# A graph and transformer kernel: output by token blocks, last head by halves, a regrouped last aggregation, iota pairs on ScalarE

## The chip, the cores and the metric

The kernel runs on one core of a Trainium2 chip. A core has five engines, each with its own instruction stream, which meet only at semaphores: TensorE (PE: matmuls and transposes, its weight loads are listed apart as PEld), VectorE (DVE), ScalarE (ACT), GpSimd (POOL) and SyncE (SP, which here only issues DMAs). The metric is the device time of one execution in microseconds (us). Before the change it is 685.41 us, the median of 3 runs (685.24 to 685.48).

## The reference, cut to what matters

256 tokens of 768 features go through a two-layer graph attention block and a four-layer transformer, each behind a layer norm and each with a residual.

```
x = x + gnn(layernorm(x), src, dst)        # 8192 edges
    h = elu(gat_layer(h, W1, 8 heads)); out = gat_layer(h, W2, 1 head)
x = x + ffn(layernorm(x))                  # 4 layers, MoE in layers 1 and 3
    return t5_layer_norm(h, ln_f)          # ln_f * h * rsqrt(mean(h*h) + 1e-6)
gat_layer: h = x @ W;  e = leaky_relu(h.a_s[src] + h.a_d[dst])
           alpha = exp(e - max) / sum over the edges into dst
           out[dst] = sum of alpha * h[src], + b
```

The graph layer is computed densely: a 256 x 256 table of edge counts, made of one-hot rows of `src` and `dst`, stands for the edge list. Every product with a weight is done in three matmuls, high x high, high x low and low x high, with a number's high part rounded to the fast fp32r format and the low part the rest.

## The kernel before, in words

Tokens lie on 128 partitions in two blocks (`tok` 0 and 1). A row of 768 features is worked in two halves of 384 columns, so a product has four groups g = 0 to 3, with `half, tok = divmod(g, 2)`, each in a PSUM bank of its own. Weights come in slabs of 128 x 2304 through a ring of four slots: SP loads a slab, ScalarE rounds it to `w_hi`, VectorE subtracts to get `w_lo` (semaphore `lo_ready`), TensorE uses both (`slab_used`). There is no planner: each engine's order is that of the written code, and semaphores hold it back.

Five places matter for the change.

The start. TensorE runs 40 matmuls of zeros to fill the time, one of them replaced by a matmul that spreads the row 0..255 over the partitions (`iota_full`). VectorE takes the statistics of x, converts the indices and the iota row into pairs of bf16 (`index_pairs`, line 881), normalises x (lines 783 to 786), makes the first two tables of one-hot rows (`one_hots`, line 888; `count_edges`, line 1448, multiplies them), and then the low parts of the turned activations (`act_low`) and of the first slab (lines 901 and 905). TensorE turns the normalised x (`turn_half`), and ScalarE copies that to `act_hi`.

Head 0 of the eight heads. Per head, the aggregation (`aggregate`, line 1397) fills PSUM; `elu_all` runs as a hand-over between ScalarE (bias, exp, high part) and VectorE (min, top, low part); `alphas` multiplies the features of the next head by the two attention vectors; `row_spread` on ScalarE spreads the result for TensorE. `alphas(1, 1, 1)` (line 932) stands ahead of VectorE's loop over heads and so ahead of `elu_all(0)`. TensorE's `features` for head i + 2 starts its third group only after ScalarE's `h_copy(i + 2, 0)` has emptied the bank, and that copy stands behind `elu_all(i)`.

The last features. `second_features` (line 1414) adds the last head's product in the order of groups 0, 2, 1, 3, with `last_row(0)` between; group 2 needs the second half's slab. ScalarE copies the groups to `h_nat` (all but group 3 before it), and VectorE multiplies token by token (lines 976 to 997): four reductions for token 0, a spread row for TensorE, then token 1. `keep_busy` (line 1289) is a run of TensorE fill. In a trace one fp32 matmul leaves two records.

The last aggregation. Scores to weights on VectorE, exp on ScalarE, then TensorE turns the weights of both destination blocks (line 1513), and only then aggregates four groups (line 1522). VectorE scales each group, adds the residual and takes its statistics (lines 1032 to 1042).

The end. TensorE's last group g = 3 is added to `res`, ScalarE squares and sums it, VectorE and GpSimd make one reciprocal root for both tokens, and VectorE does two passes over 768 columns per token (lines 1275 and 1277) ahead of one DMA per token (line 349).

## Time and profile before

| | before |
|---|---|
| median of the runs | 685.41 us |
| the profiled execution | 684.37 us |
| its span on the core | 682.7 us |
| TensorE busy in the span | 664.6 us (97%) |
| VectorE busy | 495.7 us (73%) |
| ScalarE busy | 389.7 us (57%) |
| granted TensorE clock, mean | 0.997 of full speed |

The span is what the profile covers; 1.67 us of the profiled execution lie outside it. A busy share is taken over the whole span, so an engine that waits at one place only is not found by it. The timeline is the better view here: it lists instructions by start, with the idle time ahead of one and what ended it. Rows with a count (x3) fold equal neighbours.

### The profile page before, as it was taken

Reading aid. Unit: us, or ns where it says so; the run is one execution under the profiler, and the core shown is the slowest. Engines: PE = TensorE matmul, PEld = TensorE weight load, DVE = VectorE, ACT = ScalarE, POOL = GpSimd, SP = SyncE. Lnnn points to the kernel's source line nnn. Section 1 sums busy time; section 2 is a strip of 40 time slices with the busy share of each in tenths; the row PEclk is TensorE's granted clock in tenths of the full one; section 3 lists DMA queues with packets and bytes.
Section 4 is the critical chain, followed back from the end, with each engine's and each line's share of the span. In section 5 each row is a group of like instructions: output and inputs, shape, how many; then the busy total and the mean of one; then the engine's idle time right before and its main releaser. Section 6 shows DMA issues by size and latency. Waiting matters only on the chain.

```text
span 682.7 us, 11425 instructions
## 1 busy us (share of the span) xinstructions
PE 664.6 (97%) x4322; PEld 611.1 (90%) x4322; DVE 495.7 (73%) x1185; ACT 389.7 (57%) x708; POOL 16.5 (2%) x31
## 2 busy tenths in 40 slices
PE   8999999999999999999999999999999999999994
PEld 6898999999999998888888988899988889888894
DVE  7987859587786877778773786559697637865493
ACT  4344654647474656156574775567675747756561
POOL 1000000000000000020000000000000000000000
PEclk9999999999999999999999999999999999999998
DMA  8734445372635334265521335203664222452001
GB/s 343 276 125 177 142 183 209 125 270 110 254 124 200 139 116 171 108 207 204 189 90 71 112 135 191 87 10 132 228 228 163 116 70 89 147 201 88 1 1 46
DMA packets 15121, 100.29 MB, mean 147 GB/s; under 512 B 2485, under 2 KB 2658, under 8 KB 5986
## 3 DMA queue, kind: packets, MB, share of 16 engines
q1 hardware_dynamic: 12032, 89.18, 36.3%
q0 software_dynamic: 1936, 9.86, 3.8%
q10 hardware_dynamic: 1106, 0.61, 0.4%
q8 instruction: 31, 0.51, 0.3%
q14 instruction: 16, 0.13, 0.1%
HBM read 98.83 MB, written 0.81 MB: 146 GB/s over the span
## 4 chain that ended last, share of the span: by engine, by line
issue 58%; PE 26%; DVE 10%; ACT 4%; POOL 1%; DMA 1%; ACTq 0%; SPq 0%; POOLq 0%; DVEq 0%
PE bank L1285 6%; PE bank L1287 6%; PE bank L1286 6%; PE bank L1409 4%; DVE w_lo L738 2%; PE bank L1454 1%; ACT w_hi L413 1%; ACT elu L464 1%; POOL rs_out L363 1%; PE bank L1309 1%; PE bank L1306 1%; PE bank L1304 1%; ACT elu L469 1%; DVE prod L797 1%; DMA res<-in_x 1%
## 5 line engine op out<-in xcount | busy, mean ns | idle before, releaser
L738 DVE TENSOR_TENSOR w_lo<-raw,w_hi 128x2304 fp32r<-128x2304 f32 (+3 forms) x61 | 146.9, 2411 | 20.1 <-ACT w_hi L413 17.9
L413 ACT ACTIVATE w_hi<-raw 128x2304 fp32r<-128x2304 f32 (+3 forms) x77 | 154.8, 2031 | 7.7 <-PE bank L1309 7.4
L1285 PE MATMUL bank<-w_hi,act_hi 128*128 128x384 f32 x306 | 106.3, 348 | 4.3 <-DVE w_lo L738 1.5
L1287 PE MATMUL bank<-w_hi,act_lo 128*128 128x384 f32 x306 | 102.5, 335 | 0.0
L1286 PE MATMUL bank<-w_lo,act_hi 128*128 128x384 f32 x306 | 102.4, 335 | 0.0
L1285 PE MATMUL bank<-act_hi,w_hi 128*128 128x256 f32 x336 | 99.0, 295 | 0.0
L1286 PE MATMUL bank<-act_lo,w_hi 128*128 128x256 f32 x336 | 94.9, 282 | 0.0
L1287 PE MATMUL bank<-act_hi,w_lo 128*128 128x256 f32 x336 | 94.8, 282 | 0.0
L1285 PEld LDWEIGHTS bank<-act_hi,w_hi 128*128 128x128 f32 x336 | 64.0, 191 | 7.1 <-issue 5.7
L607 ACT ACTIVATE prob<-prob,nmax 128x256 f32<-128x256 f32 x96 | 47.7, 498 | 39.4 <-DVE nmax L1070 39.2
L1285 PEld LDWEIGHTS bank<-w_hi,act_hi 128*128 128x128 f32 x306 | 57.5, 188 | 9.8 <-issue 4.0
L1286 PEld LDWEIGHTS bank<-act_lo,w_hi 128*128 128x128 f32 x336 | 64.2, 191 | 0.0
L1287 PEld LDWEIGHTS bank<-act_hi,w_lo 128*128 128x128 f32 x336 | 64.1, 191 | 0.0
L1286 PEld LDWEIGHTS bank<-w_lo,act_hi 128*128 128x128 f32 x306 | 57.5, 188 | 0.2
L1287 PEld LDWEIGHTS bank<-w_hi,act_lo 128*128 128x128 f32 x306 | 57.4, 188 | 0.0
L1304 PE MATMUL bank<-w_hi,hid_hi 128*128 128x384 f32 x162 | 56.0, 346 | 0.0
L1306 PE MATMUL bank<-w_lo,hid_hi 128*128 128x384 f32 x162 | 54.3, 335 | 0.0
L1285 PE MATMUL bank<-w_hi,hid_hi 128*128 128x384 f32 x150 | 50.8, 339 | 0.0
L1287 PE MATMUL bank<-w_hi,hid_lo 128*128 128x384 f32 x150 | 50.2, 335 | 0.0
L1286 PE MATMUL bank<-w_lo,hid_hi 128*128 128x384 f32 x150 | 50.1, 334 | 0.0
L1070 DVE CUSTOM_DVE_ANT_0 prob<-bank,bias 128x256 f32<-128x256 f32 x96 | 35.1, 420 | 12.8 <-issue 12.8
L750 DVE TENSOR_TENSOR w_lo<-raw,w_hi 128x1152 fp32r<-128x1152 f32 x32 | 43.3, 1352 | 1.0
(200 smaller groups left out, 1201.5 us busy)
## 6 DMA issues: line engine op xcount, KB each, us to landing
raw<-in_slabs SPq DMA_DIRECT2D x71, 1152.0 KB, 5.1
av<-in_avec POOLq DMA_DIRECT2D x8, 768.0 KB, 4.5
bias<-dist_dram POOLq DMA_DIRECT2D x1, 2304.0 KB, 9.9
raw<-in_slabs SPq DMA_DIRECT2D x2, 672.0 KB, 4.2
raw<-in_slabs SPq DMA_DIRECT2D x2, 576.0 KB, 6.9
res<-in_x SPq DMA_DIRECT2D x2, 384.0 KB, 3.5
av<-in_a POOLq DMA_DIRECT2D x1, 768.0 KB, 4.5
out<-v_nat SPq DMA_DIRECT2D x2, 384.0 KB, 2.3
```

The lines of the kernel that those rows point to most:

```text
L363: nc.gpsimd.tensor_tensor(rs_out[:, :], rs_in[:, :], minus_half[:, :], ALU.pow)\
L413: nc.scalar.activation(w_hi[0:rows, r, 0:n], raw[0:rows, r, 0:n], ACT.Copy)\
L607: nc.scalar.activation(prob[:, b, qb, :], prob[:, b, qb, :], ACT.Exp, scale=-1.0, bias=nmax[:, b, qb:qb + 1], accum_out=psums[:, b, qb:qb ...
L738: nc.vector.tensor_tensor(w_lo[0:rows, r, 0:n], raw[0:rows, r, 0:n], w_hi[0:rows, r, 0:n].bitcast(F32), ALU.subtract)\
L750: ins = nc.vector.tensor_tensor(w_lo[:, r, at], raw[:, r, at], w_hi[:, r, at].bitcast(F32), ALU.subtract)
L1070: ins = nc.vector.tensor_tensor_reduce(out=prob[:, b, qb, :], in0=halves(SCORE_BANK + hd % 2)[:, qb, :], in1=bias[:, hd, back], scale=-1.0 ...
L1285: nc.tensor.matmul(to, a_hi, b_hi, start=start, stop=False)
L1286: nc.tensor.matmul(to, a_hi, b_lo, start=False, stop=False)
L1287: return nc.tensor.matmul(to, a_lo, b_hi, start=False, stop=stop)
L1304: nc.tensor.matmul(to, a_hi[:, c, tok], part(w_hi, r, c, 0, HALF), start=start and c == 0, stop=False)
L1306: nc.tensor.matmul(to, a_hi[:, c, tok], part(w_lo, r, c, 0, HALF), start=False, stop=False)
L1409: last = nc.tensor.matmul(halves(banks[p])[:, c, :], h_nat[:, buf, s, (2 * p + c) * P:(2 * p + c + 1) * P], gpT[:, buf, s, :], start=s == ...
```

## The change

1. Start: ScalarE makes the iota pairs from PSUM. VectorE makes the first one-hot table between the statistics and the normalisation, and TensorE multiplies it ahead of turning x.
2. Head 0: VectorE does the first `elu_min` ahead of `alphas(1, 1, 1)`; ScalarE does `row_spread(1)` after the second bias, for which head 0 and 1 are peeled from its loop. VectorE's loop over heads is written out.
3. Last head: the groups run 0, 1, 2, 3 on TensorE, ScalarE's copies and VectorE's reductions. The two `last_row` calls both stand behind; the fill is 4, then 8 matmuls and 8 more of 64 columns (before: 5 and 13).
4. Last aggregation: only destination block 0 is turned ahead of its first group; block 1 is turned between the two groups of block 0. The last group is split in two of 192 columns, so there are five pieces instead of four, the fifth in bank 7.
5. End: each group is multiplied by the final norm's weight as soon as it is added, into the space of the attention bias. The reciprocal root is taken per token, token 0's ahead of TensorE's last group. One pass over each half then multiplies by it and adds `x1`, and each half has its DMA.

```
-            for b in range(NB):
-                sp.wait_ge(final_ready, b + 1)
-                sp.dma_start(ov[:, b, :], final[:, b, :]).then_inc(out_stored, 16)
+                for half in range(2):
+                    sp.wait_ge(final_ready, 2 * b + half + 1)
+                    sp.dma_start(ov[:, b, cols(half)], final[:, b, cols(half)]).then_inc(out_stored, 16)
...
+            act.wait_ge(iota_full, 1)
+            nc.scalar.activation(iota_b[:, :, :], bank[6][:, 0:N].unsqueeze(2).to_broadcast([P, N, 2]), ACT.Copy)\
+                .then_inc(iota_ready, 1)
...
-            with act.Fori(0, (GH - 2) // 2) as it:
+            def head_pair(it, first=False):
...
+                    if first and u == 0:
+                        elu_all(i, between=lambda: row_spread(1))
+                    else:
+                        elu_all(i, second=lambda: row_spread(i + 1))
...
-            for g in (0, 2, 1, 3):
+            for g in range(4):
...
+                own.link(nc.vector.tensor_copy(idx_b[:, :, :], idx_i[:, :, :].rearrange("p e c -> p c e")))
+                dve.wait_ge(iota_ready, 1)
+                one_hots(0)
...
-            alphas(1, 1, 1)
-            def head_pair(it, last=False):
...
+                    elu_all(i, between=(lambda: alphas(1, 1, 1)) if i == 0 else None)
...
-            with own.loop(0, GH // 2 - 2, 2 * (2 + 2 + 3)) as it:
-                head_pair(it)
-            head_pair(GH // 2 - 2, last=True)
+            for it in range(GH // 2 - 1):
+                head_pair(it, it == GH // 2 - 2)
...
+            n = 0
             for tok in range(NB):
+                for piece in range(2 + tok):
+                    n += 1
+                    first = piece * HALF if piece < 2 else HALF + HALF // 2
+                    width = HALF if not (tok and piece) else HALF // 2
+                    at = slice(first, first + width)
+                    dve.wait_ge(agg2_full, n)
+                    own.link(nc.vector.scalar_tensor_tensor(x1[:, tok, at], bank[(2 * piece + tok, 7)[piece // 2]][:, 0:width],
+                                                            grec[:, tok:tok + 1], res[:, tok, at], ALU.mult, ALU.add))
+                    ins = nc.vector.bn_stats(stats[:, tok, piece, :], x1[:, tok, at])
...
+            def last_add(g, full, value):
+                half, tok = divmod(g, 2)
+                t = res[:, tok, cols(half)]
+                dve.wait_ge(full, value)
+                nc.vector.tensor_tensor(t, bank[g][:, 0:HALF], t, ALU.add).then_inc(res_ready, 1)
+                dve.wait_ge(res_ready, 8 * L + g + 1)
+                nc.vector.tensor_tensor(weighted[:, g, :], t, lnf_sb[:, cols(half)], ALU.mult).then_inc(weighted_full, 1)
...
+            def last_out(tok):
+                dve.wait_ge(rstd_ready if tok else rstd0_ready, 2 * L + 3 if tok else 2)
+                dve.wait_ge(weighted_full, 3 + tok)
+                for half in range(2):
+                    nc.vector.scalar_tensor_tensor(final[:, tok, cols(half)], weighted[:, 2 * half + tok, :],
+                                                   rs_out[:, tok:tok + 1], x1[:, tok, cols(half)],
+                                                   ALU.mult, ALU.add).then_inc(final_ready, 1)
...
-            count_edges(0, 2)
+            count_edges(0, 1)
+            for half in range(2):
+                pe.wait_ge(nx_ready, 2 * half + 2)
+                turn_half(0, half, h_nat[:, 0])
+            count_edges(1, 2)
...
-            keep_busy(5)
+            last_row(0)
+            keep_busy(4)
             last_row(1)
-            keep_busy(13)
-            for d in range(NB):
+            keep_busy(8)
+            for _ in range(8):
+                nc.tensor.matmul(halves(6)[:, 0, 0:DK], ident[:, :], ident[:, 0:DK], start=True, stop=True)
...
+            last_turn(0)
             keep_busy(1)
             pe.wait_ge(h_ready, GH * 4 + 4)
+            pe.wait_ge(gpT_ready, GH + 1)
+            last_aggregate(0, cols(0), bank[0][:, 0:HALF])
+            last_turn(1)
+            last_aggregate(0, cols(1), bank[2][:, 0:HALF])
+            pe.wait_ge(gpT_ready, GH + 2)
+            last_aggregate(1, cols(0), bank[1][:, 0:HALF])
+            for q in range(2):
+                last_aggregate(1, slice(HALF + q * HALF // 2, HALF + (q + 1) * HALF // 2), bank[3 + 4 * q][:, 0:HALF // 2])
```

How the instructions stand on an engine, first TensorE at the start, before and then after. L1443 and L1490 are the matmuls of zeros, L1343 and L1390 the turns of x, L1454 and L1498 the edge counts.

```order
3 L1441 MATMUL bank<-iota,srcrow 128x256
4 L1443 MATMUL bank<-zeros 128x256 x24
5 L1343 MATMUL bank<-ident,h_nat 128x128 x12
6 L1454 MATMUL bank<-elu 128x256 x16
7 L1285 MATMUL bank<-w_hi,act_hi 128x384
```

```order
3 L1488 MATMUL bank<-iota,srcrow 128x256
4 L1490 MATMUL bank<-zeros 128x256 x24
5 L1498 MATMUL bank<-elu 128x256 x8
6 L1390 MATMUL bank<-ident,h_nat 128x128 x12
7 L1498 MATMUL bank<-elu 128x256 x8
8 L1332 MATMUL bank<-w_hi,act_hi 128x384
```

Eight edge-count matmuls have moved ahead of the twelve turns. Next, TensorE from the last group of the last head to the end of the last aggregation, before and after. `srcrow` rows are `last_row`, `ident` alone is fill, `e_sb` rows turn the weights, `gpT` rows aggregate.

```order
897 L1287 MATMUL bank<-w_hi,act_lo 128x384
898 L1292 MATMUL bank<-ident 128x128 x5
899 L1385 MATMUL bank<-ident,srcrow 128x128
900 L1292 MATMUL bank<-ident 128x128 x13
901 L1513 MATMUL bank<-ident,e_sb 128x128 x4
902 L1292 MATMUL bank<-ident 128x128
903 L1522 MATMUL bank<-h_nat,gpT 128x384 x8
```

```order
897 L1334 MATMUL bank<-w_hi,act_lo 128x384
898 L1432 MATMUL bank<-ident,srcrow 128x128
899 L1339 MATMUL bank<-ident 128x128 x4
900 L1432 MATMUL bank<-ident,srcrow 128x128
901 L1339 MATMUL bank<-ident 128x128 x8
902 L1559 MATMUL bank<-ident 128x64 x8
903 L1565 MATMUL bank<-ident,e_sb 128x128 x2
904 L1339 MATMUL bank<-ident 128x128
905 L1572 MATMUL bank<-h_nat,gpT 128x384 x2
906 L1565 MATMUL bank<-ident,e_sb 128x128 x2
907 L1572 MATMUL bank<-h_nat,gpT 128x384 x4
908 L1572 MATMUL bank<-h_nat,gpT 128x192 x4
```

Both `last_row` calls now follow the last group, the second turn stands inside the aggregation, and its last group is in two pieces. Last, VectorE at the end of the program, before and after; `bias` is the space that holds the weighted features.

```order
974 L738 TENSOR_TENSOR w_lo<-raw,w_hi 128x2304
975 L1102 TENSOR_TENSOR res<-bank,res 128x384 x4
976 L1054 TENSOR_TENSOR ssq<-ssq 128x2
977 L1055 TENSOR_SCALAR rs_in<-ssq 128x2
978 L1275 SCALAR_TENSOR_TENSOR v_nat<-res,rs_out,lnf_sb 128x768
979 L1277 TENSOR_TENSOR v_nat<-v_nat,x 128x768
980 L1275 SCALAR_TENSOR_TENSOR v_nat<-res,rs_out,lnf_sb 128x768
981 L1277 TENSOR_TENSOR v_nat<-v_nat,x 128x768
```

```order
1023 L1297 TENSOR_TENSOR res<-bank,res 128x384
1024 L1299 TENSOR_TENSOR bias<-res,lnf_sb 128x384
1025 L1304 TENSOR_TENSOR ssq<-ssq 128x1
1026 L1305 TENSOR_SCALAR rs_in<-ssq 128x1
1027 L1313 SCALAR_TENSOR_TENSOR v_nat<-bias,rs_out,x 128x384 x2
1028 L1297 TENSOR_TENSOR res<-bank,res 128x384
1029 L1299 TENSOR_TENSOR bias<-res,lnf_sb 128x384
1030 L1304 TENSOR_TENSOR ssq<-ssq 128x1
1031 L1305 TENSOR_SCALAR rs_in<-ssq 128x1
1032 L1313 SCALAR_TENSOR_TENSOR v_nat<-bias,rs_out,x 128x384 x2
```

The norm and output of token 0 (rows 1025 to 1027) now stand ahead of the last group's addition (row 1028), and four passes over 768 columns have become four over 384, two of them behind that addition.

## Rows read from the trace of the kernel before

**Rows 1.** The page: busy time per engine, and TensorE's granted clock in 40 slices.
```profile
PE 664.6 (97%) x4322; PEld 611.1 (90%) x4322; DVE 495.7 (73%) x1185; ACT 389.7 (57%) x708; POOL 16.5 (2%) x31
PEclk9999999999999999999999999999999999999998
```

**Rows 2.** Timeline of PE, rows with idle time: start us, us, engine, line, operation, [idle before].
```profile
68.44 0.44 PE L1285 MATMUL bank<-w_hi,act_hi 128*128 128x384 f32 x1 [1.17 <-ACT h_nat L438]
...
270.23 0.44 PE L1285 MATMUL bank<-w_hi,act_hi 128*128 128x384 f32 x1 [1.54 <-DVE w_lo L738]
...
285.70 0.44 PE L1513 MATMUL bank<-ident,e_sb 128*128 128x128 f32 x2 [0.92 <-DVE gsum L1018]
```

**Rows 3.** Timeline of the end, 673 us to the last output.
```profile
673.62 0.56 DVE L1102 TENSOR_TENSOR res<-bank,res 128x384 f32<-128x384 f32 x1 [3.12 <-PE bank L1287]
...
674.86 0.16 DVE L1054 TENSOR_TENSOR ssq<-ssq 128x2 f32<-128x2 f32 x1 [0.68 <-ACT v_nat L495]
...
675.30 0.69 POOL L363 TENSOR_TENSOR rs_out<-rs_in,minus_half 128x2 f32<-128x2 f32 x1 [30.00 <-DVE rs_in L1055]
676.03 1.02 DVE L1275 SCALAR_TENSOR_TENSOR v_nat<-res,rs_out,lnf_sb 128x768 f32<-128x768 f32 x1 [0.80 <-POOL rs_out L363]
...
678.07 2.26 SPq L349 DMA_DIRECT2D out<-v_nat  x2
679.00 0.96 DVE L1277 TENSOR_TENSOR v_nat<-v_nat,x 128x768 f32<-128x768 f32 x1
```

**Rows 4.** DMA view of 674 to 683 us: GB/s in 40 slices, issues with KB and landing.
```profile
GB/s 0 0 0 0 0 0 0 0 0 0 0 0 0 0 0 0 0 0 0 0 0 96 396 369 396 410 82 0 0 0 273 369 396 423 287 0 0 0 0 0
...
out<-v_nat SPq DMA_DIRECT2D x2, 384.0 KB, 2.3
```

**Rows 5.** Timeline of the last head, PE and DVE.
```profile
267.48 1.21 PE L1309 MATMUL bank<-w_hi,act_lo 128*128 128x384 f32 x6
...
274.43 0.55 DVE L987 CUSTOM_DVE_ANT_0 prod<-h_nat,av 128x384 f32<-128x384 f32 x1
...
276.79 0.16 DVE L996 TENSOR_TENSOR alpha<-apart 128x1 f32<-128x1 f32 x1
...
280.04 0.55 DVE L987 CUSTOM_DVE_ANT_0 prod<-bank,av 128x384 f32<-128x384 f32 x1 [1.67 <-issue]
...
281.15 3.07 PE L1292 MATMUL bank<-ident 128*128 128x128 f32 x26
```

**Rows 6.** Timeline of the last aggregation, PE and DVE.
```profile
286.20 5.33 PE L1522 MATMUL bank<-h_nat,gpT 128*128 128x384 f32 x16
...
287.79 0.62 DVE L1035 SCALAR_TENSOR_TENSOR x<-bank,grec,res 128x384 f32<-128x384 f32 x1 [1.73 <-PE bank L1522]
...
292.90 0.21 DVE L1040 BATCH_NORM_AGGREGATE mv<-stats 128x2 f32<-128x12 f32 x1
```

**Rows 7.** Timeline around head 0's elu, DVE and ACT.
```profile
57.50 0.84 ACT L464 ACTIVATE elu<-bank,b_sb 128x256 f32<-128x256 f32 x2 [1.82 <-PE bank L1409]
...
59.98 0.43 DVE L847 TENSOR_SCALAR elu<-elu 128x512 f32<-128x512 f32 x1
61.83 0.43 DVE L847 TENSOR_SCALAR elu<-elu 128x512 f32<-128x512 f32 x1 [1.43 <-ACT elu L464]
...
67.92 0.47 ACT L438 ACTIVATE h_nat<-bank 128x384 f32<-128x384 f32 x1
```

**Rows 8.** Timeline of the start, PE, DVE and ACT.
```profile
8.90 1.47 PE L1343 MATMUL bank<-ident,h_nat 128*128 128x128 f32 x12
9.25 2.35 DVE L892 TENSOR_TENSOR elu<-iota_b,idx_b 128x2048 bf16<-128x2048 bf16 x2
...
10.30 1.17 ACT L526 ACTIVATE w_hi<-raw 128x1152 fp32r<-128x1152 f32 x1
10.53 2.21 PE L1454 MATMUL bank<-elu 128*128 128x256 bf16 x16 [0.15 <-DVE elu L892]
...
12.52 1.35 DVE L901 TENSOR_TENSOR w_lo<-raw,w_hi 128x1152 fp32r<-128x1152 f32 x1
```

More of the change, by code:

```diff
@@ L393, in _ @@
             power(3)
[L394 to L397 removed]
+            for m in range(2, 2 * L + 1):
+                power(m + 2)
+            pool.wait_ge(var0_ready, 2)
+            nc.gpsimd.tensor_tensor(rs_out[:, 0:1], rs_in[:, 0:1], minus_half[:, 0:1], ALU.pow)\
+                .then_inc(rstd0_ready, 1)
+            pool.wait_ge(rs_ready, 2 * L + 3)
+            nc.gpsimd.tensor_tensor(rs_out[:, 1:2], rs_in[:, 1:2], minus_half[:, 1:2], ALU.pow)\
+                .then_inc(rstd_ready, 1)
         @block.scalar
@@ L570, in _ @@
                     graph_pT(i + 1, 1 - u)
+            head_pair(0, first=True)
+            with act.Fori(1, (GH - 2) // 2) as it:
+                head_pair(it)
             row_spread(GH - 1)
@@ L1281, in _ @@
+            last = L // 2 - 1
+            last_add(0, out_part, last * 5 + 4)
+            last_add(1, slab_used, pair_slab(last, W2_POS + 1))
+            last_add(2, out_part, last * 5 + 5)
+            last_norm(0)
+            last_out(0)
+            last_add(3, slab_used, pair_slab(last, WO_POS[1] + 1))
+            last_norm(1)
+            last_out(1)
         @block.tensor
@@ L1414, in second_features @@
             def second_features(i, rnd, r, last_head=False, between=None, hi=hid_hi, lo=hid_lo, late=None):
-                for g in (0, 2, 1, 3) if last_head else range(4):
+                for g in range(4):
                     half, tok = divmod(g, 2)
@@ L1444, in _ @@
             pe.wait_ge(ident_loaded, 16)
-            for half in range(2):
-                pe.wait_ge(nx_ready, 2 * half + 2)
-                turn_half(0, half, h_nat[:, 0])
             def count_edges(first, end):
```

107 lines of the change are left out of this document (46 added, 61 removed).

## The prediction

> **What bounds the kernel.** I read the page first, then the idle times of TensorE in the timeline, then the start, the middle hand-over and the end instruction by instruction. On the page the reader sees TensorE busy 97% at a clock that stays granted in full until its work is over [rows 1]. So time goes only where TensorE idles, where it runs fill that waits for others, or after its last matmul. The timeline of TensorE shows three such gaps: 1.17 us in head 0, 1.54 in the last head, 0.92 at the last turn of weights [rows 2]. A fourth place is the start, where its first product waits for VectorE's first `w_lo`. After its last group come 9 us without any matmul: VectorE adds that group at 673.62 and the span ends at 682.7 [rows 3]. The five parts of the change sit on these five places. From 68.44 to 268.69 and through the four layers TensorE has no other gap over 0.25 us, so a shift made early is carried to the end whole. I work from the largest part down, in the clock of the profiled execution: its 684.37 us are a 682.7 us span and 1.67 us around it, and it lies 1.04 us below the median of 685.41. I take the sum off both alike.
>
> **The end.** Before, behind the last addition at 673.62: ScalarE's square, the sum at 674.86, the root on GpSimd at 675.30, then at 676.03 the first of four passes of 768 columns at 0.96 to 1.02 us, the last ending at 679.96, and the DMA of token 1 landing 2.3 us later [rows 3, 4]. After: up to 676.03 nothing is taken away for token 1 (the added multiplication by the weight, some 0.56 us like the addition, starts at 674.2 and runs beside the square, done before 674.86). Then two passes of 384 columns. Half of 1.02 is 0.51, and a pass of that width with a PSUM operand takes 0.62 [rows 6]; I take 0.53, which ends them at 677.1 instead of 679.96: 2.86 less (2.7 with 0.62).
> Token 0's tail must fit ahead of group 3's addition. VectorE idles 3.12 us there, 3.68 with group 2's own addition of 0.56. The tail needs 676.03 - 673.62 = 2.41 plus two passes, 3.5 us. It fits by 0.2; if it misses by 0.3, the end is 0.3 later.
> The DMA: 384 KB move at 369 to 410 GB/s, about 1.0 us of the 2.3 [rows 4]. Half the bytes should move in 0.5, so land in 1.8. The first half is issued half a microsecond earlier and so is just out of the way. That is 0.5 less, bounds 0 (a half lands in 2.3 as a whole did) and 0.6. SP's issues are longer by nothing that is waited for. End: -3.35, from -2.4 to -3.5.
>
> A rule speaks against this last step. The view of bytes shows the whole output at 396 GB/s in both bursts [rows 4], that is, a transfer of this size is not slow here. The Trainium skill (DMA: Bandwidth & Descriptors, Bandwidth, Measured) asks for DMAs of 1 MiB or more and lists 0.95 us of DMA time for 64 KB against 6.15 for 1 MB. Between these two, 192 KB would take an estimated 1.6 us instead of 0.5, the second half behind the first, and the end would give only some 1.1. Its table is for loads that GpSimd issues; the row is a store from SP, and I follow the row.
>
> **The last head.** Group 0's last six matmuls start at 267.48 and follow each other at (1.21 - 0.34) / 5 = 0.174, so TensorE is free at 268.52 [rows 5]. It then waits until 270.23 for the second half's `w_lo` [rows 2]. In the new order group 1 comes there, which needs only the first half: its 18 matmuls are 3.13 us, so group 2 starts at 271.65, 1.4 us after its slab is ready. The 54 matmuls of the three groups took VectorE's view from 270.23 to 280.04 before, 9.81 us [rows 2, 5]. Begun at 268.52, and without the restart (0.1) and the row turn between them (0.1), they give VectorE group 3 at about 278.1. Is VectorE free? Before, four reductions, a spread row and the sum ran from 274.43 to 276.95 [rows 5]; two reductions more, at 0.55 and a short wait for their own sum, make 278.1. A tie, so -1.9. If only the visible wait goes, it is -1.54; if the new order costs VectorE a wait for ScalarE's copies too, -1.4. The fill behind shrinks from 5 to 4 and stays covered: 8 records at 0.118 (26 took 3.07 [rows 5]) are 0.94, against about 0.9 until VectorE's second spread row. Ahead of the turn, 16 records of 0.118 and 16 of 64 columns must fit in the 3.2 us that VectorE needs. The trace has no such width: bounds 0.06 (half) and 0.118, together 2.8 to 3.8. At the upper end the turn is 0.5 late, of which about 0.3 is hidden by ScalarE, whose copy waits for the second exp. I take 0.07 and no delay.
>
> **The last aggregation.** The first group no longer waits for the second turn (286.20, 0.92 idle ahead of it [rows 2, 6]) and can start once ScalarE has copied block 0's weights, about 285.5. That is 0.7 sooner. But VectorE sets the end: from 287.79 it works almost without a pause until 292.90, some 1.2 us per group, while TensorE delivers one in 5.33 / 4 = 1.33 [rows 6]. The second group now comes behind the moved turn (0.3), at 285.5 + 1.33 + 0.3 + the 1.59 from a group's start to VectorE = 288.7, some 0.3 sooner than before. Splitting the last group costs that back: two additions and two statistics instead of one each, so two fixed parts more of 0.16 (an addition takes 0.56 at 384 columns and 0.96 at 768 [rows 3]). Together +0.05; bounds -0.7 (all of the earlier start) and +0.6 (none of it, and the upper fill above).
>
> **Head 0.** TensorE waits 1.17 us at 68.44 for ScalarE's copy at 67.92 [rows 2, 7], which stands behind the elu. The elu's first min runs at 59.98, right behind the alphas, though its input is ready at 57.50 + 0.84 = 58.34; the second waits 1.43 us and starts at 61.83 [rows 7]. After: min at 58.38, the alphas behind it (four reductions and a sum, 2.25 us), the second min at about 60.98, 0.85 sooner, and the spread row between hides behind the wait for it. The copy comes at 67.07, and 0.3 us of the gap stay. -0.85. Bounds 0 (the alphas, now inside the hand-over, take back what the min gives) and -1.17, the whole gap. The written-out loops save register instructions on engines that are not waited for: nothing; if a longer code stalled its fetch, that would show on VectorE, which is busy 73% and has the slack.
>
> **The start.** The conversion taken from VectorE is worth 0.68 to it, but the one-hot table of 1.17 (two in 2.35 [rows 8]) now precedes the normalisation, and eight edge-count matmuls precede the turns. Turns start at 8.90 + 0.92 = 9.8 (sixteen such matmuls take 2.21 with a pause [rows 8]). ScalarE's copies and first slab half follow them: 10.30 becomes 11.2, its end 12.4. VectorE, which started the first `w_lo` at 12.52 [rows 8] because it was busy itself, can now start at 12.45. TensorE's first product, behind it at 13.9, thus keeps its time: -0.1. Bounds -0.6 (VectorE's own saving, were nothing else late) and +0.9 (the whole delay of the turns).
>
> **Sum.** -3.35 - 1.9 + 0.05 - 0.85 - 0.1 = -6.15. The profiled execution would be 684.37 - 6.15 = 678.2, the median 685.41 - 6.15 = 679.3.
>
> **Rivals.**
> 1. Small stores are slow, the rule above: the end gives 1.1, the sum is -3.9, time 681.5. For it: no transfer of 192 KB is in the trace. Against: 396 GB/s in rows 4.
> 2. The start turns into a new wait: ScalarE's copies come 0.9 late and carry through. Sum -5.15, time 680.3. For it: ScalarE has less than 0.1 to spare in my count. Against: its steps are all in the rows.
> 3. Gaps move instead of closing: in head 0 nothing is won, and in the last head only the visible 1.54. Sum -4.9, time 680.5. For it: both hand-overs pass three engines. Against: after both, TensorE has run for long without a wait.
> 4. The other side. Less fill and narrower fill around 280 to 286: TensorE's granted clock falls to its lower level, 1.2 instead of 2.4 GHz, and stays there into the first layer. Each microsecond of TensorE-bound work then costs one more, so the change is slower from 6.2 us of such work on; 8 us would give 679.3 + 8 = 687.3. For it: the clock falls on the page once the matmuls end. Against: before, it stays in full through the 0.92 and 1.54 us gaps, and the new order has gaps no longer.
> 5. The change does nothing, because the end is set by something else (0 at every place): 685.4. Only the end's chain of single waits speaks to it, and against it.
>
> **How the numbers follow.** I give the forecast with all five parts 0.64, rival 1 0.10, rival 2 0.09, rival 3 0.11, rival 4 0.04, rival 5 0.02. About 0.2% (1.4 us) is what a measurement here can tell from no change. Forecast and rivals 1 to 3 are faster by more: 0.94. Same 0.02, slower 0.04. The likeliest case by itself reaches from 678.3 to 680.3: its bounds do not fall together. The range takes in rivals 2 and 3 and stops short of the middle of rival 1: 678.0 to 681.3.
>
> **What would show it.** Right: VectorE's last pass ends about 3 us after the last addition plus 0.5, and the last store lands in 1.8; no idle of TensorE between groups 0 and 2 of the last head; the gap in head 0 near 0.3; the first `w_lo` within 0.1 of its time; the last statistics 5 us after the first group or later. Wrong: a store of 192 KB that lands in over 2.3 us, token 0's tail running past the last group's end, a granted clock under 0.9 in the slices after 280, or a gap of TensorE that was not there.

## The result, and the profile after

The changed kernel took 679.62 us, the median of 4 runs (678.15 to 680.72), beside 685.33 for the kernel before on the same chip. The ratio is 0.9916, with an interval of 0.9891 to 0.9941. The forecast was 679.3. The four runs were 678.15, 678.51 and twice 680.72; the profiled execution is one of the later pair, and the section on the start below shows where its 2 us lie. Its span is 678.9.

The page, busy time per engine and TensorE's granted clock in 40 slices, of the kernel after:

```profile
PE 666.8 (98%) x4330; PEld 613.1 (90%) x4330; DVE 496.4 (73%) x1192; ACT 390.0 (57%) x709; POOL 16.8 (2%) x32
PEclk9999999999999999999999999999999999999999
```

Nothing changed in what bounds the kernel, and on the page the clock stays granted in full [rows 1]. The timeline of TensorE after, at the three places of [rows 2]:

```profile
69.13 0.34 PE L1334 MATMUL bank<-w_hi,act_lo 128*128 128x384 f32 x1
69.47 0.44 PE L1332 MATMUL bank<-w_hi,act_hi 128*128 128x384 f32 x1
...
268.66 1.20 PE L1356 MATMUL bank<-w_hi,act_lo 128*128 128x384 f32 x6
269.70 0.33 PE L1332 MATMUL bank<-w_hi,act_hi 128*128 128x384 f32 x1
...
282.16 1.90 PE L1559 MATMUL bank<-ident 128*128 128x64 f32 x16
283.90 0.39 PE L1565 MATMUL bank<-ident,e_sb 128*128 128x128 f32 x2
284.12 0.39 PE L1339 MATMUL bank<-ident 128*128 128x128 f32 x2
284.85 1.53 PE L1572 MATMUL bank<-h_nat,gpT 128*128 128x384 f32 x4 [0.34 <-ACT gpT L614]
```

The gaps of 1.54 and 0.92 us are gone, and nearly all of the 1.17. In head 0 a start comes 0.34 behind the one before it where 0.174 is the usual spacing, so 0.17 is left. (Before, it came 1.50 behind; the 1.17 in the row counts from the end of the matmul before it.) In the last head the six last matmuls of group 0 run into group 1 without any. At the turns a wait of 0.34 for ScalarE stands where 0.92 for VectorE stood. One small gap grew: where TensorE waits for the normalised x behind the last aggregation, at 293.94, it idles 0.56 us, before 0.24, since it has less work there. VectorE sets that place, and the stretch around it did not get longer (-0.08 in the table below). Second, the end, VectorE, GpSimd and SP's stores, against [rows 3]:

```profile
671.38 1.15 DVE L1313 SCALAR_TENSOR_TENSOR v_nat<-bias,rs_out,x 128x384 f32<-128x384 f32 x2 [0.66 <-POOL rs_out L400]
672.02 4.54 SPq L352 DMA_DIRECT2D out<-v_nat  x4
672.80 0.56 DVE L1297 TENSOR_TENSOR res<-bank,res 128x384 f32<-128x384 f32 x1 [0.28 <-PE bank L1334]
...
674.04 0.16 DVE L1304 TENSOR_TENSOR ssq<-ssq 128x1 f32<-128x1 f32 x1
...
674.47 0.55 POOL L403 TENSOR_TENSOR rs_out<-rs_in,minus_half 128x1 f32<-128x1 f32 x1 [3.13 <-DVE rs_in L1305]
675.06 1.15 DVE L1313 SCALAR_TENSOR_TENSOR v_nat<-bias,rs_out,x 128x384 f32<-128x384 f32 x2 [0.67 <-POOL rs_out L403]
```

Token 0's two passes end at 672.53, 0.28 ahead of the last addition, so its tail fits. From that addition to the end of the last pass it is 3.41 us (676.21 - 672.80) where it was 6.34 (679.96 - 673.62): 2.93 less. The DMA view of 670 to 679 us, against [rows 4]:

```profile
GB/s 0 0 0 0 0 0 0 0 0 0 0 0 48 375 362 355 382 226 0 0 0 0 0 0 0 0 0 0 0 321 362 342 362 341 21 0 0 0 0 0
...
out<-v_nat SPq DMA_DIRECT2D x4, 192.0 KB, 1.9
```

The bytes move at 320 to 382 GB/s, two halves in one burst of some 1.3 us, and a half lands in 1.9 us against 2.3 for a whole token. But from the last pass to the end of the span it is 2.69 us, and before it was 2.74: nearly all of what the landing saved was spent again behind it.

The trace also holds the closing instructions, which the timeline leaves out, and they show where. From VectorE's last pass to the last landing it is 2.35 us before and 1.93 after, 0.42 less. From the last landing to the end of the span it is 0.39 before and 0.76 after, 0.37 more. SyncE's wait for the stores passes 0.02 us behind the last landing in both. Its closing instruction (DRAIN) follows that wait by 0.15 before and by 0.46 after.

### The profile page after: what moved, and what is told of

Its sections match the earlier page's. It is cut to its first block, busy times and chain, and to the rows that moved or that the text cites. A ratio compares the mean times of both kernels' runs of the same rounds, so it can differ in the third digit from the quotient of the medians.

```text
span 678.9 us, 11318 instructions
## 1 busy us (share of the span) xinstructions
PE 666.8 (98%) x4330; PEld 613.1 (90%) x4330; DVE 496.4 (73%) x1192; ACT 390.0 (57%) x709; POOL 16.8 (2%) x32
## 4 chain that ended last, share of the span: by engine, by line
PE 81%; DVE 8%; ACT 6%; issue 3%; DMA 1%; POOL 0%; ACTq 0%; POOLq 0%; DVEq 0%
PE bank L1332 16%; PE bank L1334 15%; PE bank L1333 15%; PE bank L1456 4%; PE bank L1351 4%; PE bank L1597 4%; PE bank L1623 4%; PE bank L1356 4%; PE bank L1353 4%; PE bank L1610 3%; ACT w_hi L420 2%; PE bank L1498 2%; DVE w_lo L755 2%; PE bank L1390 1%; DMA idx_i<-in_dst 1%
```

## Where the time went: distances inside one execution

The start of an execution differs by some 2 us between runs of the same kernel. So the sizes of the parts are read as distances that don't hold the start. For each profile, in us:

```
kernel                     first    restart   group 3   last      last      end of
                           product  in head 0 on DVE    variance  addition  span
before                      13.93    68.44    280.04    292.90    673.62    682.7
after                       16.13    69.47    279.27    292.16    672.80    678.9
difference of stretches         -1.17     -1.80     +0.03     -0.08     -2.98
```

The row of differences gives for each column the change of the stretch since the column before it. "Group 3 on DVE" is the first reading of the last head's last group, "last variance" the BATCH_NORM_AGGREGATE behind the last aggregation. The sum is -6.00 from the first product to the end. The start comes on top: in this profile of the changed kernel it is 2.20 later, which is why the span fell by 3.8 us only.

## Experiments

Twelve kernels were timed, each in five rounds beside the kernel before on the same chip, and profiled once. Those under one heading ran together, and so did the first two headings; `m_sp` came last, alone.

### The same kernel again, and the end undone

`again` is the changed kernel without any edit.

> The changed kernel once more. Its four runs so far fall into two groups, 678.15 and 678.51 against 680.72 twice, and its profiled execution had a start 2.2 us late: the dst indices landed 7.7 us after their issue (3.9 before the change) and TensorE's fill of zeros kept the slow pitch until about 10 us. Theory 1: the start takes one of two courses by luck, so the runs again split, about 678.3 and 680.7, and the profile's first product stands at 13.9 or at 16.1 accordingly. Theory 2: the late start belongs to the changed kernel, and every execution has its first product at 16 us; then the split of the runs has another cause.

It took 678.47 (677.85 to 680.15), ratio 0.9899 (0.9882 to 0.9915), 1.15 below the first measurement. From its first product at 13.97 to the last addition it took 656.74 us, the first time 656.67: inside, both executions are equal to 0.1 us, and their spans differ by the start alone. So the start takes one of two courses in the same kernel (theory 1).

`u_end` has the end of before: both tokens' root together, four passes of 768 columns, two stores.

```
-                nc.vector.tensor_tensor(weighted[:, g, :], t, lnf_sb[:, cols(half)], ALU.mult).then_inc(weighted_full, 1)
...
-                for half in range(2):
-                    nc.vector.scalar_tensor_tensor(final[:, tok, cols(half)], weighted[:, 2 * half + tok, :],
```

> The changed kernel with the end of the kernel before (one root for both tokens, two passes of 768 per token, whole-token stores). My theory: 3.0 us slower than the changed kernel; from the last addition to the end of the span 9.1 us instead of 6.1. Rival: the early per-token work does not matter and only the halved passes do; the loss is then under 2 us.

It took 681.61 (681.29 to 683.71), ratio 0.9942 (0.9928 to 0.9955): 3.14 above `again`. From last addition to the end of the span it is 9.11 (681.9 - 672.79), with 9.08 before and 6.10 after. The end is worth 3.0 us, and the rival (under 2 us) fell. Its last rows show the old end whole:

```profile
672.79 0.56 DVE L1113 TENSOR_TENSOR res<-bank,res 128x384 f32<-128x384 f32 x1 [3.12 <-PE bank L1298]
...
678.17 0.96 DVE L1288 TENSOR_TENSOR v_nat<-v_nat,x 128x768 f32<-128x768 f32 x1
```

### Last head and head 0 undone

`u_last` restores the order 0, 2, 1, 3 and the old places of fill and `last_row`.

```
-            for g in range(4):
+            for g in (0, 2, 1, 3):
```

> The changed kernel with groups 0, 2, 1, 3 in the last head, and the row turns and fill of before. My theory: 1.9 us slower, TensorE idles 1.5 us again ahead of group 2 and VectorE's last reductions start later by 1.9. Rival: VectorE's own chain hides part of it, loss 1.0 or less.

It took 680.57 (679.57 to 682.79), ratio 0.9938 (0.9921 to 0.9954), 2.1 above `again`. TensorE and VectorE in its profile:

```profile
268.50 0.45 PE L1332 MATMUL bank<-w_hi,act_hi 128*128 128x384 f32 x1 [1.51 <-DVE w_lo L755]
...
278.30 0.55 DVE L1000 CUSTOM_DVE_ANT_0 prod<-bank,av 128x384 f32<-128x384 f32 x1 [1.67 <-issue]
```

The old gap is back, and VectorE again idles 1.67 us before it gets group 3. With the change the same place on VectorE reads:

```profile
279.15 0.16 DVE L1009 TENSOR_TENSOR alpha<-apart 128x1 f32<-128x1 f32 x1
279.27 0.55 DVE L999 CUSTOM_DVE_ANT_0 prod<-bank,av 128x384 f32<-128x384 f32 x1
```

No idle is left. TensorE's last group of this head is issued by 279.06, VectorE's own work of four reductions, a spread row and a sum ends at the same moment: the tie that the forecast named. The rival (1.0 or less) fell: from first product to last addition `u_last` needs 1.77 us more than the changed kernel (658.44 against 656.67).

`u_head0` puts the first min behind the alphas again, and `row_spread(1)` into its old place.

```
-                    elu_all(i, between=(lambda: alphas(1, 1, 1)) if i == 0 else None)
+            alphas(1, 1, 1)
```

> The changed kernel with head 0's elu as before (alphas ahead of the first min, spread row between, VectorE's loop). My theory: the 1.2 us gap of TensorE ahead of the third group of the features of head 2 is back, loss 0.9 to 1.2 us. Rival: the gap is covered by something else since the start moved, loss 0.

It took 679.85 (679.39 to 681.31), ratio 0.9918 (0.9904 to 0.9932), 1.4 above `again`. The gap returns whole:

```profile
70.19 0.44 PE L1327 MATMUL bank<-w_hi,act_hi 128*128 128x384 f32 x1 [1.17 <-ACT h_nat L445]
```

From first product to this restart it is 54.50 us (before 54.51, after 53.34), and to the last addition 657.86 against 656.67. Head 0 is worth 1.17 us, and the rival (0) fell.

### Start and last aggregation undone

`u_start` gives VectorE the iota conversion again and both one-hot tables behind the normalisation.

```
-            nc.scalar.activation(iota_b[:, :, :], bank[6][:, 0:N].unsqueeze(2).to_broadcast([P, N, 2]), ACT.Copy)\
```

> The changed kernel with the start of before. In the profiles of the changed start the first product comes 6.56 us after VectorE begins to convert the indices (16.13 - 9.57, 13.97 - 7.41, 15.69 - 9.13, 13.22 - 6.65), unless the fill of zeros runs long; before it was 13.93 - 6.63 = 7.30. Theory now: the changed start is worth 0.7 us, so the runs are 0.7 slower and this interval is 7.3. My prediction had 0.1. Rival: 7.30 was set by the fill in that one profile, and the interval is 6.6 here too.

It took 679.17 (678.98 to 679.51), ratio 0.991 (0.9892 to 0.9927), 0.7 above `again`, which was timed on another occasion. From the start of VectorE's conversion of the indices to the first product it took 7.09 us (14.68 - 7.59), before 7.30, and 6.56 with the change (16.13 - 9.57, and 13.97 - 7.41 in `again`). So with indices that come at 7.4 or later the start gained 0.5 to 0.7. The theory had 7.3 here and the rival 6.6; the theory is nearer.

`u_agg` turns both blocks ahead of the first group and works the last group whole.

```
-            last_turn(0)
+            for d in range(NB):
...
-            last_aggregate(0, cols(0), bank[0][:, 0:HALF])
-            last_turn(1)
```

> The changed kernel with the last aggregation of before: both turns first, four groups. My theory: the earlier start and the split cancel, difference within 0.2 us, and the stretch from VectorE's first reading of group 3 to the second variance is 13.1 us as with the change (13.16). Rival: the regrouping helps by its earlier start, 0.5 us slower here.

It took 678.54 (677.93 to 680.19), ratio 0.9901 (0.9883 to 0.9919), the same as `again` within what can be measured. From group 3 on VectorE to the last variance it took 12.85 (290.15 - 277.30), with the change 12.89 and before 12.86. The old wait is back and costs nothing more; the rival, 0.5 slower, fell:

```profile
282.95 0.44 PE L1560 MATMUL bank<-ident,e_sb 128*128 128x128 f32 x2 [0.64 <-DVE gsum L1031]
```

`v_nosplit` keeps the turn between the groups and works the last group whole.

```
-            for q in range(2):
-                last_aggregate(1, slice(HALF + q * HALF // 2, HALF + (q + 1) * HALF // 2), bank[3 + 4 * q][:, 0:HALF // 2])
+            last_aggregate(1, cols(1), bank[3][:, 0:HALF])
```

> The changed kernel with the last group of the aggregation in one piece, the moved turn kept. My theory: VectorE sets the end of this stretch and has two fixed parts less, so it is 0.3 us faster than the changed kernel, 12.85 for the stretch. Rival: TensorE's last group sets it, and the split lets VectorE start on the first piece sooner, so 0.2 to 0.3 slower.

It took 679.95 (677.73 to 680.36), ratio 0.991 (0.9891 to 0.9929): four of its six runs lie at 679.8 to 680.4, and its profiled one starts its first product at 16.11. The times say nothing on 0.3 us; the distance does. VectorE's last passes after the change, and in `v_nosplit`:

```profile
290.61 0.40 DVE L1053 SCALAR_TENSOR_TENSOR x<-bank,grec,res 128x192 f32<-128x192 f32 x1
291.05 0.36 DVE L1055 BATCH_NORM_STATS2 stats<-x 128x6 f32<-128x192 f32 x1
291.32 0.40 DVE L1053 SCALAR_TENSOR_TENSOR x<-bank,grec,res 128x192 f32<-128x192 f32 x1
291.76 0.36 DVE L1055 BATCH_NORM_STATS2 stats<-x 128x6 f32<-128x192 f32 x1
292.16 0.24 DVE L1057 BATCH_NORM_AGGREGATE mv<-stats 128x2 f32<-128x18 f32 x1
```

```profile
290.62 0.60 DVE L1052 SCALAR_TENSOR_TENSOR x<-bank,grec,res 128x384 f32<-128x384 f32 x1
291.25 0.56 DVE L1054 BATCH_NORM_STATS2 stats<-x 128x6 f32<-128x384 f32 x1
291.85 0.21 DVE L1056 BATCH_NORM_AGGREGATE mv<-stats 128x2 f32<-128x12 f32 x1
```

VectorE reaches the last group at the same moment without any idle in either, so two pieces only add fixed parts: 292.16 against 291.85, and the aggregate itself takes 0.03 longer. The split loses 0.34, and the rival, that it lets VectorE start sooner, fell. The earlier first group wins about that much: with the moved turn and no split the stretch is 12.57 (291.85 - 279.28), with neither 12.85 (`u_agg`).

`v_whole` stores each token in one DMA again, with all the rest of the new end.

```
-                for half in range(2):
-                    sp.wait_ge(final_ready, 2 * b + half + 1)
-                    sp.dma_start(ov[:, b, cols(half)], final[:, b, cols(half)]).then_inc(out_stored, 16)
+                sp.wait_ge(final_ready, 2 * b + 2)
+                sp.dma_start(ov[:, b, :], final[:, b, :]).then_inc(out_stored, 16)
```

> The changed kernel with one store of 384 KB per token instead of two of 192 KB. My theory: landing 2.3 us instead of 1.9, the span ends 0.4 later after the last pass. Rival (the batching rule): fewer and larger stores land as soon, and the closing steps after four stores, which took 0.75 us against 0.42 after two, shrink again, so the end is the same or sooner.

It took 678.12 (678.05 to 680.51), ratio 0.9893 (0.9872 to 0.9914). Its end, timeline and DMA view:

```profile
672.52 0.56 DVE L1296 TENSOR_TENSOR res<-bank,res 128x384 f32<-128x384 f32 x1 [0.28 <-PE bank L1333]
...
674.77 1.15 DVE L1312 SCALAR_TENSOR_TENSOR v_nat<-bias,rs_out,x 128x384 f32<-128x384 f32 x2 [0.67 <-POOL rs_out L402]
```

```profile
out<-v_nat SPq DMA_DIRECT2D x2, 384.0 KB, 2.4
```

From the last pass at 675.92 to the end at 678.7 it is 2.78 us, with the halves 2.69. Half as large a store lands 0.5 sooner (1.9 against 2.4), and the end of the span gets 0.09 of it. That is the part of the forecast that failed: the passes gave what they should, the store did not. The theory for this run (0.4 later) failed too; its rival had named the closing steps, and they do shrink. From the last landing to the end it is 0.38 us with two stores and 0.76 with four.

The number of stores is not all of it. In `v_idxsp`, `m_sp` and `m_sp_fill` below, which keep the four stores, it is only 0.40, and SyncE's closing instruction follows its wait by 0.17. There the last landing itself is late, 2.45 to 2.51 us behind the last pass instead of 1.93: SyncE issues the second half 0.75 behind the first instead of 0.53, and one of the store's sixteen completions comes 0.28 behind the others. What makes the closing instruction late in one set and the completion in the other stays open.

### Why the same kernel starts at 14 or at 16

The first product of the changed kernel stood at 16.13 in one profile and 13.97 in the other. The start of after, then of `again` (TensorE and VectorE, to be read with [rows 8]):

```profile
6.56 4.68 PE L1490 MATMUL bank<-zeros 128*128 128x256 bf16 x24
...
9.57 0.23 DVE L900 CAST idx_b<-idx_i 128x128 bf16<-128x128 int32 x1 [2.55 <-DMA idx_i<-in_dst]
...
14.71 1.36 DVE L916 TENSOR_TENSOR w_lo<-raw,w_hi 128x1152 fp32r<-128x1152 f32 x1
...
16.13 0.45 PE L1332 MATMUL bank<-w_hi,act_hi 128*128 128x384 f32 x1 [1.23 <-DVE w_lo L916]
```

```profile
5.76 2.79 PE L1490 MATMUL bank<-zeros 128*128 128x256 bf16 x24
...
7.41 0.23 DVE L900 CAST idx_b<-idx_i 128x128 bf16<-128x128 int32 x1 [0.44 <-DMA idx_i<-in_dst]
...
13.97 0.44 PE L1332 MATMUL bank<-w_hi,act_hi 128*128 128x384 f32 x1 [1.23 <-DVE w_lo L916]
```

Two things differ. `dst`, 32 KB, landed 7.7 us after its issue and 5.5 in `again` (before 3.9), and the 24 matmuls of zeros took 4.68 us and 2.79. In the ten profiles of the changed kernel and its variants that have the indices on ScalarE's queue, `dst` took 4.4 to 7.7 us, while `src`, issued just ahead of it, took 3.7 to 3.9 in all. (Both count on one semaphore, and the profile puts the first half of the landings down to `src`. What is sure is when the last of them came, since VectorE waits for all.) The wide spacing alone is enough for a late start: `u_end` had its indices on time (VectorE converts at 6.71), a fill of 4.72 us, and its first product at 16.04. Four kernels tell these two apart.

`v_idxsp` lets SyncE issue the index loads behind x.

```
+            sp.dma_start(idx_i[:, 0, :], src.rearrange("(p c) -> p c", p=P)).then_inc(idx_loaded, 16)
+            sp.dma_start(idx_i[:, 1, :], dst.rearrange("(p c) -> p c", p=P)).then_inc(idx_loaded, 16)
...
-            act.dma_start(idx_i[:, 0, :], src.rearrange("(p c) -> p c", p=P)).then_inc(idx_loaded, 16)
-            act.dma_start(idx_i[:, 1, :], dst.rearrange("(p c) -> p c", p=P)).then_inc(idx_loaded, 16)
```

> The changed kernel with one difference: the two DMAs that load src and dst are issued by SyncE, right behind x's two blocks and ahead of the identity, instead of by ScalarE. In the profiles so far dst landed anywhere from 3.9 to 7.7 us after its issue, and TensorE's first product came 6.6 us behind VectorE's first conversion of the indices. Theory (the late dst sets the start): with the indices in the queue behind x, dst lands within about 4.5 us of its issue in every profile, the first conversion starts at 6.6 to 7.0, the first product at 13.2 to 13.8, the median is near 678.0 and its spread is under 1.5 us. Rival 1 (x is what then comes late: its blocks and the identity share the queue with two more transfers): the statistics of x or the turns start 0.5 or more later, and the first product stays at 14 or above. Rival 2 (it is the fill, not the indices: 24 matmuls of zeros in 4.7 instead of 2.8 us): some profile or runs still show the first product near 16, and the times still spread over 2 us.

It took 678.28, its four runs within 0.17 us (678.19 to 678.36), ratio 0.9905 (0.9889 to 0.9922). `dst` landed in 3.9 us, and x was not late:

```profile
5.97 2.79 PE L1490 MATMUL bank<-zeros 128*128 128x256 bf16 x24
...
6.98 0.22 DVE L900 CAST idx_b<-idx_i 128x128 bf16<-128x128 int32 x1
...
13.55 0.44 PE L1332 MATMUL bank<-w_hi,act_hi 128*128 128x384 f32 x1 [1.23 <-DVE w_lo L916]
```

The first product at 13.55 is what the first theory said. The time is 0.3 above what it said, since the end of the span comes 2.93 us behind the last pass here instead of 2.69, by the late completion told above. That all four runs were early is no proof that they always are: `m_sp` below has the same loads.

`v_shortfill` has 28 matmuls of zeros instead of 40, the indices on ScalarE's queue.

```
-            for n in range(40):
+            for n in range(28):
```

> The changed kernel with 28 instead of 40 matmuls of zeros at the start. In some profiles 24 of them took 4.7 us, at a spacing of 0.2, and ended at 11.2, after which the first product came at 16; in others 2.8 us, and it came at 13.2 to 14.7. Theory (two separate causes make the start late, late indices and slow fill): where the indices come in time the shorter fill ends before VectorE's first tables are there in either case, so only late indices are left: the first product at 14 or sooner where the conversion starts by 7.5. Time near 678.2, the slowest runs under 680. Rival (the fill is what brings the granted clock up): with less of it the turns and the first products run at the slow spacing, the first product comes at 15 or later in every run, and the median is 679.5 or above.

It took 678.73 (678.07 to 679.1), ratio 0.991 (0.9894 to 0.9927). The fill ended 1.48 us before the first table was there, the indices were converted at 7.68, and the first product came at 14.23, again 6.55 behind that. The rival, that less fill would make all runs late, fell (the slowest was 679.1); the first theory's 14 or sooner was for a conversion by 7.5, and this fits.

`m_sp_fill` joins both of these with the whole last group, and `m_sp` the early indices with the whole last group and all 40 fills. Their diffs are those above.

> The changed kernel with three differences: the indices are loaded by SyncE behind x, 28 instead of 40 matmuls of zeros, and the last group of the last aggregation is worked whole instead of in two pieces. The whole group gave 0.35 us less between the first product and the last addition than the changed kernel's, 656.34 against 656.7; the start by both other edits should put the first product at 13.2 to 13.8 in every run. Theory: the effects add, the span is 13.5 + 656.35 + 6.05 = 675.9 and the time 677.6, with a spread under 1.5 us, 0.9 below the changed kernel's median. Rival: the start does not gain by earlier indices because the clock or x sets it; then the time is 678.5 or more, and the only gain is the 0.35.

It took 678.35 (677.48 to 678.65), ratio 0.9902 (0.9886 to 0.9919). The forecast of 677.6 was missed. Inside it was right, 656.35 us from first product to last addition, but the first product came at 14.37 with the indices converted at 6.77:

```profile
6.56 2.74 PE L1489 MATMUL bank<-zeros 128*128 128x256 bf16 x12
...
12.96 1.36 DVE L916 TENSOR_TENSOR w_lo<-raw,w_hi 128x1152 fp32r<-128x1152 f32 x1 [0.30 <-ACT w_hi L536]
```

> The changed kernel with two differences: the indices are loaded by SyncE behind x (with that alone the first product came at 13.55 and the four times lay within 0.2 us), and the last group of the last aggregation is worked whole. The 40 matmuls of zeros stay. Theory: the two add: first product at 13.5, last addition 656.35 later, end 6.05 to 6.3 after that, span 676.0 to 676.3, time near 677.9, 0.4 below the kernel with early indices alone, spread under 1 us. Rival: the fill's slow spacing comes by itself, whatever the queues (with 28 fills, early indices and the whole group 12 fills took 2.74 us and the first product came at 14.4): then the first product is at 14.4 or later in some runs and the median is 678.4 or above.

It took 678.20 (677.54 to 680.45), ratio 0.9908 (0.989 to 0.9925), two of five runs at 680.2 and 680.5. The theory (677.9, a spread under 1 us) was missed. By these times the late start happens with early indices too, as the rival said, though the median stayed under its 678.4. Its profiled run had the close spacing, but from 6.39 on, and the first product at 13.95:

```profile
6.39 2.79 PE L1489 MATMUL bank<-zeros 128*128 128x256 bf16 x24
...
12.54 1.36 DVE L916 TENSOR_TENSOR w_lo<-raw,w_hi 128x1152 fp32r<-128x1152 f32 x1 [0.30 <-ACT w_hi L536]
```

With the indices on time VectorE waits 0.30 for ScalarE in both, which is rival 2 of the forecast: the turns, and with them ScalarE's copies, then stand behind the fill and the first eight edge counts. That holds where the fill ends late. `u_last` had its indices as early (converted at 6.65), but its fill began at 5.59, and the start came 0.7 us sooner, with no wait for ScalarE:

```profile
5.59 2.79 PE L1490 MATMUL bank<-zeros 128*128 128x256 bf16 x24
...
13.22 0.44 PE L1332 MATMUL bank<-w_hi,act_hi 128*128 128x384 f32 x1 [1.23 <-DVE w_lo L916]
```

One sum fits eleven of the twelve profiles with the changed start, whatever the queue of their indices and the length of their fill: TensorE's first edge count begins as soon as both the first one-hot table and the fill are done, and the first product follows 4.9 us behind it (8.31 and 13.22 in `u_last`, 9.02 and 13.95 in `m_sp`, 11.21 and 16.13 after, 11.12 and 16.04 in `u_end`). Early indices bring the table forward, and an early end of the fill is needed as well. `m_sp_fill` needs 5.3, because its first edge counts still have the wide spacing.

What makes the spacing wide is TensorE's granted clock, though the column of this view shows 1.00 in all. The view counts as full whatever lies ahead of the trace's first record of the clock, and that record, of full clock, begins at different times: 4.4 to 6.2 us into the span in nine profiles, 9.8 to 10.5 in the other five, which are the five with wide spacing. In the five the spacing changes from 0.21 to 0.11 within 0.15 us of that moment, as it does in `again`: at 4.93 there (record from 4.79), at 10.53 after (10.46), at 10.68 in `u_end` (10.54), and among the edge counts of `m_sp_fill` at 9.91 (9.84). A matmul of the same width takes twice as long ahead of it, so this is the lower of the clock's two levels, 1.2 instead of 2.4 GHz. The fill follows: in the nine its long run begins at 5.59 to 6.39, in the order in which the clock rose, in the five at 6.56. Up to 4.4 us TensorE did the same in every profile, matmuls of zeros from 1.46 on. Why the rise comes at one time or the other, these runs do not show. The view of 6.5 to 9 us, first after, then `again`; the clock is the column behind the busy times, and TensorE ran 13 matmuls in one and 19 in the other:

```profile
6.50:9.00 2.50, 2.50 (x13) 1.72 (x13) 0.45 (x4) 0.60 (x1) 1.35 (x2) 1.00 1.01 361
```

```profile
6.50:9.00 2.50, 2.05 (x19) 1.58 (x17) 2.00 (x6) 0.00 (x0) 1.36 (x2) 1.00 1.02 373
```

No combination beats the changed kernel by more than can be measured; the medians of `v_idxsp`, `m_sp_fill`, `m_sp` and `v_whole` are 1.3 to 1.5 below its first one and 0.1 to 0.4 below `again`, and their ratios to the kernel before (0.9893 to 0.9908) lie on both sides of its 0.9899.

## Why the prediction was right, point by point

**The end: forecast -3.35, measured -2.98.** The passes were forecast at -2.86 and gave -2.93. Token 0's tail was to fit by 0.2 and fitted by 0.28. The step that was mis-sized is the store. "Half the bytes should move in 0.5, so land in 1.8": they landed in 1.9, but the end of the span moved by 0.05 only (2.74 to 2.69 from the last pass), and by 0.09 against the same kernel with whole stores. The forecast took the landing for the end of the program, and the time behind the landing grew by as much, from 0.39 to 0.76 us. Most of that is SyncE's closing instruction, 0.46 instead of 0.15 behind its wait for the stores.

**The last head: forecast -1.9, measured -1.80,** and 1.77 by the undo. The tie between VectorE's own work and TensorE's group 3 is in the rows. The nearest miss is in the fill behind it: 16 records of 64 columns (8 matmuls) fill 1.74 us (282.16 to 283.90), 0.109 each, and the 16 of 128 columns ahead of them 1.78 (280.38 to 282.16); I had put 0.07. That made the turn 0.4 later than its input, the sum that VectorE has ready at 283.51, and cost nothing, because the copy behind it waits for ScalarE's second exp. The forecast had named that cover.

**The last aggregation: forecast +0.05, measured +0.03.** Both halves of the sum were right as well: the split costs 0.34 (forecast 0.3) and the earlier group gives that back.

**Head 0: forecast -0.85, measured -1.17,** its lower bound. The rows say where the 0.3 between them are. DVE and ACT after, against [rows 7]:

```profile
59.56 0.84 ACT L471 ACTIVATE elu<-bank,b_sb 128x256 f32<-128x256 f32 x2 [1.70 <-PE bank L1456]
60.43 0.43 DVE L864 TENSOR_SCALAR elu<-elu 128x512 f32<-128x512 f32 x1 [0.45 <-ACT elu L471]
62.91 0.42 DVE L864 TENSOR_SCALAR elu<-elu 128x512 f32<-128x512 f32 x1
...
68.95 0.47 ACT L445 ACTIVATE h_nat<-bank 128x384 f32<-128x384 f32 x1
```

From min to min it is 2.48, where I had 2.60 (58.38 to 60.98), and ScalarE's bias comes 0.14 sooner behind the first product (43.43 us, before 43.57). The copy follows the second min by 6.04 as before (6.09). These three, 0.12, 0.14 and 0.05, are the missing 0.3.

**The start: forecast -0.1, measured -0.5 to -0.7** from the indices to the first product. The working had ScalarE ready at 12.4, VectorE starting `w_lo` at 12.45 and the first product keeping its time at 13.9. `m_sp` does just that: it converts the indices at 6.86, starts `w_lo` at 12.54 behind ScalarE and has its first product at 13.95, where before has 6.63, 12.52 and 13.93. The step that failed is "turns start at 8.90 + 0.92". Before, the turns stood at 8.90 right behind the fill, not behind VectorE, so the sum takes for granted that the fill ends where it did, and beside that that the indices come on time again. In `u_last` the fill begins 0.68 earlier, and with indices as early as before the first product comes at 13.22, 0.7 sooner. Where the indices came at 7.4 or later, as in both profiles of the changed kernel, VectorE itself is the chain: it doesn't wait from the conversion to `w_lo`, and its saving of 0.68 comes through. Rival 2 had the place right for three profiles, each with a wait of 0.30.

What the forecast left out is larger than the part: the indices and the rise of the clock move the start by 2 us from run to run, and it took the start of one execution, 13.93, as given. By their times the kernel before has late starts too: beside `again` two of its eleven runs took 686.8 and 687.1, the others 684.5 to 685.6. So luck has a share in the number. The working added up to -6.15, the measured parts to -6.0 and the start's -0.5 to -0.7, which is more. That the median of 679.62 lies within 0.3 of 679.3 owes something to what are, by their times, two late starts among its four runs (680.72 twice) and none among the four before; `again`, with mostly early ones, came to 678.47.

**The rivals.** 1 (small stores are slow) did not happen as priced: two halves moved in 1.3 us at 320 to 382 GB/s, 0.65 each. The Trainium skill (DMA: Bandwidth & Descriptors, Measured) lists 0.95 us for 64 KB and 6.15 for 1 MB, for loads issued by GpSimd, by which I had estimated 1.6 for 192 KB; for this store the trace does not agree. That halving the last store is worth little holds here for another reason, the time behind the landing. 3 (gaps move) fell at both places. 4: from 280 us on the clock stayed in full. 5 fell.

## What to carry to other kernels

Price a part by the distance between two events on both sides of it, not by the median alone: medians of the same kernel differed here by 1.15 us, the distances by 0.07. A shorter last store pays only as far as nothing behind its landing grows; look from the last instruction to the end of the span, and split that at the last landing. When a view shows a clock of 1.00 but the same matmul takes twice as long, believe the spacing. Splitting a last group helps only if its consumer waits for the producer; where VectorE is busy without a pause, each further piece costs its fixed parts, here 0.32 us.

## What the runs showed of the hardware that I had not expected

- A 32 KB load as second in ScalarE's queue landed anywhere from 3.9 to 7.7 us after its issue, its twin ahead of it, as the profile divides them, in 3.7 to 3.9. Issued by SyncE behind x it took 3.9 to 4.5 in three profiles.
- TensorE, busy with the same matmuls of zeros from 1.46 us on, got its full clock at 4.4 to 6.2 us in nine executions and at 9.8 to 10.5 in five. Until then they came 0.21 us apart, from then on 0.11. The view's column shows 1.00 for both, since it counts as full what lies ahead of the first record.
- f32 matmuls of 64 columns took as long as those of 128, 0.109 against 0.111 us for each record in rows of 16.
- Halving a store shortened its landing from 2.4 to 1.9 us and the span by 0.09. Behind the last landing the program took 0.38 us more with four stores than with two (0.76 against 0.38), but in three kernels with four it took 0.40, with a late last completion instead.
